# ScalarE instead of GpSimd casts the adjacency tiles to fp8, with the orders of four engines merged anew

### Which function is being tuned?

```python
# per graph (8 graphs, 1024 nodes, 128 features); adj is a 0/1 matrix
h = relu(layernorm(x)); x = x + gat_8_heads_of_32(h, adj)   # L0: 8-head attention, then a
                                                           # 1-head attention (W2, a2), elu, + h
h = relu(layernorm(x)); x = x + elu(gat_1_head(h, adj))
h = relu(layernorm(x)); x = x + gat_1_head(h, adj)
h = relu(layernorm(x)); x = x + two_way_mean(h, adj)
# two_way_mean: w = rows of adj.T, each divided by its sum
#   region = batchnorm(w @ h @ K1 + b1);  people = batchnorm(w.T @ region @ K2 + b2)
# attention: e = leaky_relu(f1[:, None] + f2[None, :]), masked by adj, softmax over the row,
#   times the projected features; the batch norms run over all 8 graphs
```

### Which lines change?

The cast `a8` goes from GpSimd's list to ScalarE's, as an `activation` with Copy of the same tile; its steps stand between ScalarE's drains `tr`, the drains of the 1-head layer (`out1 1`) and those of the next graph's first layer. `conv` no longer waits for the casts of the graph before. The lists of TensorE, ScalarE and VectorE are also put in another order in many places, among them: TensorE's `C tr 0` to `C tr 4` stand one place earlier among the `wt 1` steps, and `gstat` and `gq` before `bc 1`; ScalarE's `C lin 0` stands behind `C tr 0`, and `A post3 1 0` behind `C proj 0`; VectorE's `A val 0 1` stands before `A sel 0`.

```diff
--- before.py
+++ after.py
@@ -55,39 +55,40 @@
     pe="""
 A mask 0, A mask 1, A mask 2, L tp 2, A mask 3, L proj 2, L bc 2, L rows 2, L mean 2, A mask 4, L wt 2 0,
 L wt 2 1, L wt 2 2, L wt 2 3, A mask 5, A mask 6, A mask 7, A head 0 0, A head 0 1, A head 1 0,
-A head 1 1, A head 2 0, L tp 3, A head 2 1, L proj 3, A head 3 0, L bc 3, A head 3 1, A head 4 0,
-A head 4 1, L wt 3 0, L wt 3 1, L wt 3 2, L wt 3 3, A head 5 0, A head 5 1, A head 6 0, A head 6 1,
+A head 1 1, L tp 3, A head 2 0, A head 2 1, L proj 3, A head 3 0, L bc 3, A head 3 1, A head 4 0,
+L wt 3 0, A head 4 1, L wt 3 1, L wt 3 2, L wt 3 3, A head 5 0, A head 5 1, A head 6 0, A head 6 1,
 L tp 4, L gproj, A head 7 0, A head 7 1, L gagg 0, L gagg 1, L gagg 2, A tp 1 0, L gagg 3, L gagg 4,
-L gagg 5, L gagg 6, L gagg 7, A tp 1 1, A proj 1, A bc 1, L gstat, A rows 1, L gq, L gout, C tr 0,
-A mean 1, A wt 1 0, C tr 1, A wt 1 1, C tr 2, A wt 1 2, A wt 1 3, C tr 3, C tp 0, C tr 4, C proj 0,
+L gagg 5, L gagg 6, L gagg 7, A tp 1 1, A proj 1, L gstat, L gq, A bc 1, L gout, A rows 1, A mean 1,
+C tr 0, A wt 1 0, C tr 1, A wt 1 1, C tr 2, A wt 1 2, C tr 3, A wt 1 3, C tr 4, C tp 0, C proj 0,
 C rows 0, C tr 5, C mean 0, C tr 6, C tr 7
 """,
     act="""
-A sel 0, A sel 1, L ln 2 0, L ln 2 1, A mask 0, L lin 2, A mask 1, L tp 2, A mask 2, C conv 0, L proj 2,
-A mask 3, L rows 2, L arg 2, L mean 2, C conv 1, A mask 4, L out1 2, L post3 2 0, A mask 5, C conv 2,
-C conv 3, A mask 6, L post3 2 1, A mask 7, L ln 3 0, L ln 3 1, A head 0 0, A head 0 1, A sel 2,
-A head 1 0, L lin 3, A head 1 1, A sel 3, A head 2 0, L tp 3, A head 2 1, A sel 4, L proj 3, A head 3 0,
-L arg 3, C conv 4, A head 3 1, A sel 5, A head 4 0, A sel 6, L out1 3, A head 4 1, L post3 3 0,
-A head 5 0, L post3 3 1, L ln 4 0, C conv 5, L ln 4 1, A sel 7, A head 5 1, L lin 4, L tp 4, A head 6 0,
-L gproj, A head 6 1, L gcut1 0, A comb3 0, L gcut2 0, A head 7 0, A head 7 1, C conv 6, L gagg 0,
-L gagg 1, L gagg 2, L gagg 3, L gagg 4, A tp 1 0, L gagg 5, A comb3 1, A tp 1 1, L gagg 6, L gagg 7,
-A proj 1, L gcut1 1, C ln 0 0, L gcut2 1, L gstat, C ln 0 1, C conv 7, A rows 1, L gq, A arg 1, C lin 0,
-L gout, C tr 0, C tr 1, C tr 2, A mean 1, A out1 1, C tr 3, C tp 0, A post3 1 0, C proj 0, A post3 1 1,
-C tr 4, C rows 0, C arg 0, C tr 5, C mean 0, C tr 6, C tr 7
+A sel 0, C conv 0, L ln 2 0, L ln 2 1, A mask 0, L lin 2, A mask 1, A sel 1, L tp 2, L proj 2, L rows 2,
+C conv 1, A mask 2, L arg 2, A mask 3, L mean 2, A mask 4, C conv 2, L out1 2, A mask 5, A mask 6,
+L post3 2 0, L post3 2 1, A mask 7, A head 0 0, C conv 3, L ln 3 0, L ln 3 1, A head 0 1, A sel 2,
+L lin 3, A head 1 0, A head 1 1, A sel 3, L tp 3, A head 2 0, A sel 4, A head 2 1, L proj 3, L arg 3,
+A head 3 0, A head 3 1, A sel 5, A sel 6, A head 4 0, L out1 3, A head 4 1, A head 5 0, C conv 4,
+A head 5 1, A sel 7, L post3 3 0, L post3 3 1, L ln 4 0, L ln 4 1, A head 6 0, L lin 4, L tp 4, C conv 5,
+L gproj, A head 6 1, C conv 6, L gcut1 0, A comb3 0, L gcut2 0, A head 7 0, A head 7 1, L gagg 0,
+L gagg 1, L gagg 2, L gagg 3, L gagg 4, A tp 1 0, L gagg 5, A comb3 1, L gagg 6, L gagg 7, A tp 1 1,
+A proj 1, L gcut1 1, A rows 1, L gcut2 1, C ln 0 0, L gstat, C ln 0 1, C conv 7, L gq, A arg 1, L gout,
+C tr 0, C lin 0, C a8 0, C tr 1, A mean 1, C a8 1, C tr 2, C a8 2, C a8 3, C a8 4, C tr 3, C a8 5,
+A out1 1, C a8 6, C tp 0, C a8 7, C proj 0, A post3 1 0, C tr 4, A post3 1 1, C rows 0, C arg 0, C tr 5,
+C mean 0, C tr 6, C tr 7
 """,
     dve="""
-A cut2 0, L ln 2 0, L ln 2 1, L lin 2, A sel 0, A sel 1, L rows 2, L rng 2, L arg 2, L val 2, L wt 2 0,
-L wt 2 1, L wt 2 2, L wt 2 3, A val 0 1, A cut1 1, A cut2 1, L post2 2 0, L post2 2 1, L post3 2 0,
+A cut2 0, L ln 2 0, L ln 2 1, L lin 2, A val 0 1, A sel 0, A cut1 1, L rows 2, L rng 2, L arg 2, L val 2,
+L wt 2 0, L wt 2 1, A cut2 1, L wt 2 2, L wt 2 3, A sel 1, L post2 2 0, L post2 2 1, L post3 2 0,
 L post3 2 1, L ln 3 0, L ln 3 1, L lin 3, A sel 2, A sel 3, A sel 4, L rng 3, L arg 3, L val 3, L wt 3 0,
 L wt 3 1, A sel 5, L wt 3 2, L wt 3 3, A sel 6, L post2 3 0, L post2 3 1, L post3 3 0, L post3 3 1,
 L ln 4 0, L ln 4 1, A comb1 0, L lin 4, A sel 7, A comb2 0, L gcut1 0, A comb3 0, L gcut2 0, A comb1 1,
-A comb2 1, A comb3 1, L greg, C ln 0 0, L gcut1 1, A rows 1, C ln 0 1, L gcut2 1, C lin 0, A rng 1,
-A arg 1, A val 1, A wt 1 0, A wt 1 1, A wt 1 2, A wt 1 3, L gend, A post2 1 0, A post2 1 1, C rows 0,
+A comb2 1, A comb3 1, C ln 0 0, L greg, A rows 1, L gcut1 1, C ln 0 1, C lin 0, A rng 1, L gcut2 1,
+A arg 1, A val 1, A wt 1 0, A wt 1 1, L gend, A wt 1 2, A wt 1 3, A post2 1 0, A post2 1 1, C rows 0,
 C rng 0, A post3 1 0, C arg 0, A post3 1 1, C val 0 0, C cut1 0, C degrees
 """,
     pool="""
-A sel 0, A sel 1, L rng 2, A sel 2, A sel 3, A sel 4, L rng 3, A sel 5, A sel 6, C a8 0, A rng 1, C a8 1,
-C a8 2, C a8 3, C a8 4, C a8 5, A sel 7, C rng 0, C a8 6, C a8 7
+A sel 0, A sel 1, L rng 2, A sel 2, A sel 3, A sel 4, L rng 3, A sel 5, A sel 6, A rng 1, C rng 0,
+A sel 7
 """)
 
 
@@ -489,15 +490,7 @@
                 if h + 1 < H:
                     broadcast(g, h + 1)
 
-            def a8(g, t):
-                if g.off >= 2 and t == 0:
-                    wait(late, g.next(-2), "gen_full", USE[4]["gagg"] + NT)
-                wait(prep, g, "adj_conv", t + 1)
-                alone()
-                nc.gpsimd.tensor_copy(A8[:, g.par, t, :], A16[:, t, :], saturate=False).then_inc(prep.S["a8_done"], 1)
-                wait(prep, g, "a8_done", t + 1)
-
-            run(pool, "pool", dict(rng=rng, sel=sel, a8=a8))
+            run(pool, "pool", dict(rng=rng, sel=sel))
 
             nc.gpsimd.tensor_tensor(mhalf[:, 1:2], ones[:, 0:1], mhalf[:, 0:1], ALU.pow).then_inc(w_pool, 1)
             pool.wait_ge(w_pool, 5)
@@ -527,11 +520,18 @@
                 if t == 0 and g.off >= 1:
                     before = g.next(-1)
                     wait(prep, before, "at_full", NT)
-                    wait(prep, before, "a8_done", NT)
                     wait(prep, before, "deg_ready", 1)
                 act.wait_ge(adj_land[t % 2], g.value(16 * HT, 16 * (t // 2 + 1)))
                 nc.scalar.activation(A16[:, t, :], adj_in[:, t % 2, :], ACT.Copy,
                                      accum_out=deg[:, t:t + 1]).then_inc(prep.S["adj_conv"], 1)
+
+            def a8(g, t):
+                if g.off >= 2 and t == 0:
+                    wait(late, g.next(-2), "gen_full", USE[4]["gagg"] + NT)
+                wait(prep, g, "adj_conv", t + 1)
+                alone()
+                nc.scalar.activation(A8[:, g.par, t, :], A16[:, t, :], ACT.Copy, saturate=False)\
+                    .then_inc(prep.S["a8_done"], 1)
 
             def tr(g, u):
                 wait(prep, g, "at_full", u + 1)
@@ -695,7 +695,7 @@
             nc.scalar.preload_act_table_set("natural_log_exp_and_others")
             act.wait_ge(w_pe, 1)
             nc.scalar.activation(WX3[:, 0:F], early.gen[:, 0, 0:F], ACT.Copy).then_inc(w_act, 1)
-            run(act, "act", dict(conv=conv, tr=tr, ln=ln, lin=lin, tp=tp, proj=proj, rows=rows, mean=mean, arg=arg, sel=sel,
+            run(act, "act", dict(conv=conv, a8=a8, tr=tr, ln=ln, lin=lin, tp=tp, proj=proj, rows=rows, mean=mean, arg=arg, sel=sel,
                           mask=mask, head=head, out1=out1, comb3=comb3, post3=post3,
                           gproj=gproj, gcut1=gcut1, gcut2=gcut2, gagg=gagg, gstat=gstat, gq=gq, gout=gout))
```

### What does the profiler show before the change?

One profiled execution on the slowest core, in us unless ns is written; L12 is line 12 of the kernel. 1 busy time (PEld: TensorE's weight loads), 2 busy tenths in 40 slices (PEclk: granted clock), 3 DMA queues, 4 the chain that ended last, 5 costly groups with the idle time before them and its releaser, 6 DMA issues.

```text
span 1843.2 us, 51839 instructions
## 1 busy us (share of the span) xinstructions
PE 1544.6 (84%) x21620; PEld 1317.4 (71%) x21620; DVE 1425.9 (77%) x2535; ACT 855.7 (46%) x1756; POOL 205.5 (11%) x171
## 2 busy tenths in 40 slices
PE   1695699897989699897989699897989799865587
PEld 1495589875987589875987589875987589755553
DVE  3777799968998699868897699869897789845424
ACT  4452635446444535545554536545544525512214
POOL 1210201011001101011002101011102101000000
PEclk9897899998999899998999899998999899987777
DMA  5010000110010110110010010110010000004003
GB/s 164 24 40 24 10 29 33 37 35 24 26 48 2 36 45 17 37 35 24 26 48 11 27 47 15 37 35 24 26 48 13 1 2 3 2 27 134 1 4 91
DMA packets 45776, 60.40 MB, mean 33 GB/s; under 512 B 4577, under 2 KB 34529, under 8 KB 45537
## 3 DMA queue, kind: packets, MB, share of 16 engines
q1 hardware_dynamic: 45536, 56.98, 10.1%
HBM read 45.81 MB, written 11.01 MB: 31 GB/s over the span
## 4 chain that ended last, share of the span: by engine, by line
PE 54%; DVE 29%; issue 11%; ACT 4%; DMA 1%; SPq 0%; POOL 0%; DVEq 0%; POOLq 0%; ACTq 0%
PE early_mps L1197 10%; PE early_mps L1214 10%; PE late_gen L1249 7%; PE early_mps L1249 5%; DVE early_m L918 5%; PE late_gen L1307 5%; PE early_gen L1161 4%; DVE late_ring L937 3%; DVE early_m L925 2%; PE late_gen L1285 2%; PE late_gen L1161 2%; PE early_gen L1249 2%; DVE xres L1011 2%; PE late_gen L1274 1%; DVE early_hn L946 1%
## 5 line engine op out<-in xcount | busy, mean ns | idle before, releaser
L1214 PE MATMUL early_mps<-early_vf,early_m 128*128 128x66 bf16 x12288 | 409.0, 196 | 37.1 <-ACT early_vf L626 27.4
L1214 PEld LDWEIGHTS early_mps<-early_vf,early_m 128*128 128x128 fp8e4 x12288 | 405.6, 98 | 43.9 <-issue 43.0
L1197 PE MATMUL early_mps<-early_vf,ADJ 128*128 128x264 bf16 x1536 | 213.2, 301 | 70.8 <-DVE early_vf L907 66.0
L918 DVE TENSOR_SCALAR early_m<-early_fb,early_nf 128x1024 fp8e4<-128x1024 f32 x320 | 244.2, 828 | 28.8 <-PE early_mps L1214 26.7
L1197 PEld LDWEIGHTS early_mps<-early_vf,ADJ 128*128 128x128 fp8e4 x1536 | 155.1, 102 | 124.3 <-issue 75.2
L1249 PE MATMUL late_gen<-late_hn,late_ring 128*128 128x129 f32 x2048 | 234.3, 277 | 5.2 <-DVE late_ring L937 4.7
L1249 PEld LDWEIGHTS late_gen<-late_hn,late_ring 128*128 128x128 f32 x2048 | 231.5, 193 | 8.2 <-issue 6.0
L612 ACT ACTIVATE early_m<-early_fb,early_bigf 128x1024 uint8<-128x1024 f32 x192 | 205.4, 1140 | 20.4 <-PE early_mps L1214 12.9
L475 POOL PARTITION_BROADCAST early_fb<-early_rows x64 | 101.0, 1579 | 595.5 <-DVE early_m L925 581.7
L937 DVE SCALAR_TENSOR_TENSOR late_ring<-late_ht,late_fac,ADJ 128x1024 f32<-128x1024 f32 x128 | 162.2, 1325 | 5.3 <-PE late_gen L1249 4.6
L925 DVE TENSOR_TENSOR early_m<-early_m,ADJ 128x1024 uint32<-128x1024 uint32 x128 | 151.1, 1223 | 2.7
(11 more groups left out here) (239 smaller groups left out, 2210.6 us busy)
## 6 DMA issues: line engine op xcount, KB each, us to landing
adj_in<-in_adj SPq DMA_DIRECT2D x64, 512.0 KB, 3.7
xres<-in_x SPq DMA_DIRECT2D x8, 512.0 KB, 4.2
gt_dram<-late_hn SPq DMA_DIRECT2D x7, 512.0 KB, 2.7
early_vf<-gt_dram SPq DMA_DIRECT2D x14, 256.0 KB, 5.2
x_dram<-xres SPq DMA_DIRECT2D x6, 512.0 KB, 4.9
ADJ<-x_dram SPq DMA_DIRECT2D x6, 512.0 KB, 7.8
out<-ADJ SPq DMA_DIRECT2D x12, 256.0 KB, 3.5
out<-xres SPq DMA_DIRECT2D x4, 256.0 KB, 3.7
```

Of the source, the lines that this page charges most:

```text
L918: go(nc.vector.tensor_scalar(early.M[:, h % 2, t, :], early.Fb[:, h % 2, :], early.nf2[:, k:k + 1], None, ALU.is_ge, saturate=False))
L1197: last = nc.tensor.matmul(early.mps[:, i % 2, 0:H * E], AT[:, g.par, j, i * P:(i + 1) * P], V0[q][:, j, :, E:2 * E], start=(j == 0 and q = ...
L1214: last = nc.tensor.matmul(early.mps[:, k % 2, i * 2 * E:(i + 1) * 2 * E], early.M[:, h % 2, j, (HT * f + i) * P:(HT * f + i + 1) * P], V0[ ...
```

### How long did it take before?

| what | value |
|---|---|
| median of 3 runs | 1845.35 us |
| the profiled execution's own time | 1845.32 us |
| its span | 1843.2 us |
| busy PE, PEld | 1544.6 us (84%), 1317.4 us (71%) |
| busy DVE, ACT, POOL | 1425.9 us (77%), 855.7 us (46%), 205.5 us (11%) |
| chain that ended last | PE 54%, DVE 29%, issue 11%, ACT 4% |
| POOL casts to fp8 (L497) | 64, 86.3 us busy, mean 1348 ns, shortest 1034 ns, longest 1867 ns |
| ACT drains of transposed tiles (L541) | 64, mean 1021 ns |
| the mask's matmuls (L1197), idle before them | 70.8 us, of it 66.0 us until DVE's L907 |

### Faster or slower?

New time over old: 1.0055, so slower.

The change made the kernel slower: 1851.91 us against 1840.56 us before (medians of 19 runs each), a ratio of 1.0055 with a 95% interval from 1.0045 to 1.0066. The profiled execution took 1852.55 us with a span of 1850.4 us; that of before took 1845.32 us with 1843.2 us.

What follows compares the result with a forecast made beforehand. Where the change acts, a serial chain through TensorE, ScalarE and VectorE was taken to set the end. Sum: 1845.3 - 12 + 3 + 1.5 - 2.5 = about 1835 us, with 1820 to 1849 in 8 of 10 cases.

Steps and rivals of the forecast that it cites:

- The chain from the projection to the mask gets shorter by 1.7 us per graph: Once per graph, ahead of the mask: without two GpSimd casts, VectorE's L873 and L1010 save 0.84 us each, 1.7 us.
- Seven such stretches give 12 us: Seven of the eight graph preparations run in such a stretch, 1.7 us each: 12 us gained.
- The eight copies fit into ScalarE's gaps, at most 0.5 us per graph: Five or six of eight ScalarE copies fit idle gaps in the 1-head layer; at most 0.5 us per graph, 3 in all.
- The start-up loses 3 us and gets 1 to 2 back: In the start-up two or three copies push back the first projection, 3 us; VectorE's undisturbed operations give back 1 to 2.
- The new orders gain 2 to 3 us: Reordering elsewhere, values before the first comparison and heads drained before the layer norm: 2 to 3 us gained, little sizing.
- Its case for slower: Copies and moved steps delay ScalarE's projection and row drains by 2 us or more per graph: about 1852 us; slower 0.16.

### Why was the prediction wrong: the moved casts gained, a moved drain cost more?

The prediction was 1835 us, a gain of 10 us on 1845.3, with 1849 us as its upper bound; the kernel took 1851.9 us, 0.55% more than before (1840.6 us in 19 runs each).

The main cause of the slowdown is the new place of one drain on ScalarE. Before, ScalarE computes the last head's comparison (`sel 7`, 3.2 us) and then drains the second half of head 5 (`head 5 1`); in the change it drains first. With these two put back in their old order (and the small logarithm of the layer norm ahead of them), the changed kernel takes 1840.7 us instead of 1851.9; with this segment of ScalarE's list alone put into the kernel before, that kernel takes 1862.4 instead of 1841.5 us. The early drain lets TensorE run the second half of head 6 at once. It saves nothing, since the next thing on the path is the fourth normalization (L557), for which ScalarE waits until VectorE has its factors. ScalarE's timeline in the change, with the drain (L626), the comparison (L612) and the normalization:

```profile
1372.32 0.39 ACT L626 ACTIVATE early_vf<-early_mps 128x264 f32<-128x264 f32 x1 [1.56 <-PE early_mps L1214]
1372.60 3.21 ACT L612 ACTIVATE early_m<-early_fb,early_bigf 128x1024 uint8<-128x1024 f32 x3
...
1380.65 3.19 ACT L557 ACTIVATE late_un<-xres,late_nmr,late_rstd 128x128 f32<-128x128 f32 x8 [4.21 <-DVE late_nmr L811]
```

Before the change, ScalarE's timeline has the comparison first and then the drain:

```profile
1365.99 3.23 ACT L612 ACTIVATE early_m<-early_fb,early_bigf 128x1024 uint8<-128x1024 f32 x3
1369.12 0.37 ACT L626 ACTIVATE early_vf<-early_mps 128x264 f32<-128x264 f32 x1
1371.56 3.19 ACT L557 ACTIVATE late_un<-xres,late_nmr,late_rstd 128x128 f32<-128x128 f32 x8 [2.07 <-DVE late_nmr L811]
```

The late drain at 1369.12 us kept half a head for TensorE to do during the normalization. In the change nothing is left for it: it stands idle for 4.17 us directly ahead of the transposes, and the granted clock, at 0.50, then falls on them and on the product with K1. The product starts 5.28 us after the normalization does, against 5.25 us before, so the idle time itself costs nothing here; the product takes 3.78 instead of 2.05 us. From the start of the normalization to the start of head 7 that makes 8.85 us (1380.65 to 1389.50) instead of 7.13 us (1371.56 to 1378.69). In the six graphs of the steady loop the product takes 2.05 us in each of the four kernels with the late drain, and 3.6 to 3.8 us in each of the four with the early one.

The moved segment also puts the logarithm and exponential of the layer norm behind the comparison. That is not what costs: VectorE's variance (L799), which they wait for, comes 6.0 to 6.2 us before the normalization in every one of these graphs, in all eight kernels, because VectorE has four other operations to do in between.

The Trainium skill, "TensorE: Matmul & The Clock Gate", section "HAM oscillation — how this bites in real kernels", says that idle gaps of TensorE bring the lower clock and that what follows the gap pays for it; this trace agrees, with the same product at 3.78 us behind the gap against 2.05 us at full clock. Gaps of nearly the same length cost little or much by what stands behind them: 3.80 us ahead of the half head in the kernel before, 3.50 us there in the changed kernel with ScalarE's segment as before (1839.6 us), and 4.17 us ahead of the transposes in the change.

Step by step:

- *The chain from the projection to the mask gets shorter by 1.7 us per graph, because GpSimd's casts no longer hold VectorE up.* The mechanism was right and the size nearly so. The stretch from the next graph's row projections to its mask went from 19.0 to 17.5 us, to 17.4 us when the casts alone were moved, and stayed at 19.0 us when the casts stayed. But it was not two operations freed: GpSimd's broadcasts moved up onto VectorE. In one graph the four operations that GpSimd touches (L869, L873, L1010, L1011) went from 5.31 to 3.73 us, with L873 longer (1.29 us instead of 1.03), L869 shorter (0.22 instead of 1.21) and L1010 shorter (0.69 instead of 1.54; in every second graph it takes 1.64, and L1011 is the short one). The Trainium skill, "SBUF — State Buffer", section "Who interferes with whom", says that a VectorE instruction with two inputs in SBUF contends with a GpSimd instruction that reads SBUF, and that the order of issue decides which one waits; the trace agrees, with L1010 at 0.69 us where it starts 0.06 us ahead of a broadcast and at 1.53 us where it starts 0.05 us behind a cast.
- *Seven such stretches give 12 us.* This term was too large. In the steady loop each is worth 1.5 us, but in the kernel with the casts alone moved that was lost again in other stretches, and a graph took 205.9 us as before; the low-clock time grew from 25.0 to 27.8 us per graph, and why it fell there more often was not tested. The move alone gained 0.27% (0.10 to 0.44), 5.0 us (1.8 to 8.1; 7.1 between the medians, 1837.1 against 1844.2 us), where the prediction had 7.5 us for it after its own deductions. That the two are near each other is luck: in the profiled executions the gain came at the start and behind the last mask, and none of it in the loop, where the prediction had put it.
- *The eight copies fit into ScalarE's gaps, at most 0.5 us per graph.* This held for the stretch in which they run: one takes 1.05 us, and the stretch grew by 0.2 us per graph.
- *The start-up loses 3 us and gets 1 to 2 back.* The first mask came 6.9 us later in the change and 4.3 us later with the casts alone moved, more than was forecast, but by the second mask both were ahead of before, by 1.4 and 2.5 us.
- *The new orders gain 2 to 3 us.* This is the step that failed. They cost: with the casts left on GpSimd, the new orders made the kernel slower by 1.13%, 19.5 us (1863.7 against 1844.2 us). The prediction gave the largest part of the diff a gain with no row under it. In the page before, the waits of L1214 for ScalarE's drains (27.4 us) look like a cost that an earlier drain takes away, and it did: they are 3.7 us after. The wait turned up again in front of L1149, where it was worth more.
- *Its case for slower was that the copies and moved steps delay the drains of projection and rows by 2 us or more, with 1852 us as the result.* That did not happen: the two stretches with these drains together went from 42.3 to 41.0 us per graph. That 1852 us is what was measured is a coincidence.

The moved segment explains nearly all of the new orders' cost: 20.9 us alone in the kernel before, 19.5 us for all new orders together. The rest of the reordering gains nothing: the changed kernel with the segment as before took 1839.6 us, the casts alone 1837.1 us on the same chip.

Of the 3.4 us per graph that the segment costs in the kernel before, 1.0 us lies in the stretch with the moved drain and 2.4 us behind it, between the last layer's aggregation (`gagg`) and the 1-head layer's weights (`wt 1`), where nothing was moved. The traces show where the 2.4 us go. TensorE's timeline, ahead of and in the 1-head layer's projection (L1161), in the kernel before:

```profile
1397.94 1.09 PE L1149 MATMUL early_gen<-ident,early_hn 128*128 128x128 f32 x8 [0.35 <-DVE early_hn L982]
1400.02 3.83 PE L1161 MATMUL early_gen<-WX,early_rows 128*128 128x129 f32 x32 [0.99 <-ACT early_rows L524]
```

And with the segment alone moved:

```profile
1417.36 1.09 PE L1149 MATMUL early_gen<-ident,early_hn 128*128 128x128 f32 x8 [1.20 <-DVE early_hn L982]
1419.44 5.47 PE L1161 MATMUL early_gen<-WX,early_rows 128*128 128x129 f32 x32 [0.99 <-ACT early_rows L524]
```

Counted from the start of the aggregation, these transposes end 0.9 us later (14.05 instead of 13.14 us, means over the six graphs), and the projection takes 5.47 instead of 3.83 us in all six: it runs partly at the granted clock of 0.50. In the change the projection is slow in four of the six graphs, and there the segment costs less than in the kernel before, 11 to 12 us; in the four kernels with the late drain the projection takes 3.8 us in every graph. Why the low clock meets the projection in some graphs and not in others stays open. That it comes from ScalarE's conversion of the seventh tile (`conv 6`) standing ahead of the aggregation's first split (`gcut1 0`) was tried and is wrong: with that conversion later the kernel took 1851.5 us.

### What carries over to other kernels?

- A wait of an engine that something else paces can't be taken away by feeding the engine earlier; it moves on. Ask what will stand behind the wait then, and keep slack work (here half a head) for the time in which the path runs on another engine.
- When a diff makes one clear move and a hundred small ones, the small ones need their own rows: read for each engine which wait ends last at the moved steps, and give an unsized reordering a range on both sides and no gain.
- For freed VectorE time beside GpSimd, look at what GpSimd does next: what stood in line behind the removed instruction moves up onto VectorE's next steps.

### What did the runs show of the hardware?

- The same 16 matmuls with K1 took 2.05 us at full clock and 3.78 us at the granted clock of 0.50. Eight kernels with the same matmuls ranged from 22.1 to 31.2 us of low clock per graph, and from 0.9973 to 1.0115 in time. The sum of the low clock alone does not give the time: the change and the kernel with the casts alone moved have 27.7 and 27.8 us of it, at 1.0055 and 0.9973. What it falls on counts too.
- A VectorE instruction of 128x8 elements (L897) took 0.17 us alone and 1.01 us beside one of GpSimd's casts; GpSimd's cast took 1.03 us with VectorE idle and up to 1.87 us among VectorE's instructions, while ScalarE's copy of the same tile took 1.05 us beside anything.
